# The group norm's scale and shift, moved from ScalarE to GpSimd, in a four-layer attention kernel

**Profile.** How to read it: one execution, slowest core, us unless ns; L and a number is a source line. 1 busy time by engine, 2 the same in 40 slices (tenths; PEclk the granted TensorE clock), 3 DMA queues, 4 the chain that set the end, 5 groups by cost and what they waited for, 6 DMA issues and landing times.

```text
span 2303.3 us, 41605 instructions
## 1 busy us (share of the span) xinstructions
PE 2156.2 (94%) x16748; PEld 1154.2 (50%) x16748; DVE 1688.6 (73%) x3104; ACT 1471.8 (64%) x1722; POOL 379.9 (16%) x517
## 2 busy tenths in 40 slices
PE   5999999999999999999999999999999988999999
PEld 3443343434633367333663347633475334745888
DVE  6898898889688866787678876788767965672433
ACT  1566677767477754778448774587646875477555
POOL 3101101220121211112110211202111030021121
PEclk7899999999999999999999999999999999999999
DMA  5403132231221303031130402304031040000000
GB/s 135 83 12 88 35 75 63 41 79 16 55 48 43 52 20 78 16 66 29 49 63 2 93 1 52 61 2 92 2 83 20 2 88 6 6 6 1 6 6 19
DMA packets 48591, 97.46 MB, mean 42 GB/s; under 512 B 7824, under 2 KB 10640, under 8 KB 48272
## 3 DMA queue, kind: packets, MB, share of 16 engines
q1 hardware_dynamic: 48400, 94.81, 20.0%
HBM read 55.98 MB, written 37.75 MB: 41 GB/s over the span
## 4 chain that ended last, share of the span: by engine, by line
PE 72%; DVE 18%; issue 4%; ACT 3%; DMA 1%; POOL 1%; SPq 0%; POOLq 0%; ACTq 0%; DVEq 0%
PE outs L1335 17%; PE work L1281 15%; DVE part_max L1073 13%; PE outs L1375 10%; PE pairs L1353 8%; PE pairs L1309 6%; PE pairs L1197 5%; PE work L1206 5%; PE pairs L1206 3%; ACT probs L962 2%; PE work L1203 1%; DVE o_turn L1085 1%; DVE stats L1011 1%; DMA q_stack<-shift_parts 1%; DVE neg_max L1105 1%
## 5 line engine op out<-in xcount | busy, mean ns | idle before, releaser
L1073 DVE TENSOR_REDUCE part_max<-work 128x1 f32<-128x512 f32 x2048 | 1284.1, 680 | 244.2 <-PE work L1281 239.2
L962 ACT ACTIVATE probs<-pairs 128x1024 f32<-128x1024 f32 x1024 | 1004.4, 1022 | 374.0 <-PE pairs L1309 361.6
L1281 PE MATMUL work<-k_stack,q_stack 62*128 62x512 f32 x2048 | 729.1, 463 | 32.7 <-DVE part_max L1073 25.7
L1309 PE MATMUL pairs<-q_stack,k_stack 64*128 64x512 f32 x2048 | 607.7, 441 | 20.7 <-DMA q_stack<-shift_parts 10.4
L1335 PE MATMUL outs<-probs,v_heads 128*32 128x256 f32 (+1 forms) x5448 | 591.8, 499 | 6.2 <-DVE o_turn L1085 6.1
L1281 PEld LDWEIGHTS work<-k_stack,q_stack 62*128 62x128 f32 x2048 | 317.4, 188 | 555.8 <-DVE part_max L1073 408.1
L1105 DVE TENSOR_REDUCE neg_max<-pairs 128x1 f32<-128x1024 f32 x128 | 156.6, 1223 | 254.1 <-PE pairs L1353 254.0
L1309 PEld LDWEIGHTS pairs<-q_stack,k_stack 64*128 64x128 f32 x2048 | 274.6, 187 | 76.3 <-ACT probs L962 51.8
L969 ACT ACTIVATE probs<-pairs,neg_max 128x1024 f32<-128x1024 f32 x128 | 142.8, 1115 | 241.2 <-DVE neg_max L1105 241.2
L1375 PE MATMUL outs<-v_full,probs 128*128 128x128 f32 x2048 | 259.6, 280 | 4.8 <-issue 4.8
L1375 PEld LDWEIGHTS outs<-v_full,probs 128*128 128x128 f32 x2048 | 242.4, 192 | 37.5 <-issue 34.3
(11 more groups left out here) (126 smaller groups left out, 1122.0 us busy)
## 6 DMA issues: line engine op xcount, KB each, us to landing
k_scratch<-parts SPq DMA_DIRECT2D x64, 256.0 KB
q_scratch<-parts SPq DMA_DIRECT2D x64, 256.0 KB
k_stack<-k_scratch SPq DMA_DIRECT2D x64, 256.0 KB, 7.1
q_stack<-q_scratch SPq DMA_DIRECT2D x64, 256.0 KB, 9.7
k_stack<-k_scratch SPq DMA_DIRECT2D x64, 128.0 KB, 8.4
q_stack<-q_scratch SPq DMA_DIRECT2D x64, 128.0 KB, 10.6
q_stack<-shift_parts SPq DMA_DIRECT2D x256, 4.0 KB
tmp<-x SPq DMA_DIRECT2D x7, 512.0 KB, 3.4
```

The lines of the kernel that those rows point to most:

```text
L962: nc.scalar.activation(probs[:, plan.prob[u], 2 * n:2 * n + 2, :], pairs[:, plan.half["pair", t], :, :], ACT.Exp, scale=HEAD_SCALE).then_i ...
L1073: nc.vector.tensor_reduce(part_max[:, r % 2, column:column + 1], bank_of(("tile", r, n)), AX_X, ALU.max, negate=True).then_inc(tile_max, 1)
L1281: nc.tensor.matmul(bank_of(("tile", r, n)), qs[rows, i, a, heads, P * t:P * (t + 1)], ks[rows, i, keys, heads, :], start=True, stop=True). ...
L1309: last = nc.tensor.matmul(pairs[:, plan.half["pair", t], half, :], ks[rows, i, key // QT, first + n, P * (key % QT):P * (key % QT + 1)], q ...
```

**Old kernel.**

| | before |
|---|---|
| median of 3 runs | 2293.45 us (2292.23 to 2298.7) |
| the profiled execution | 2305.12 us, span 2303.3 us |
| TensorE matmuls busy | 2156.2 us, 94% |
| VectorE busy | 1688.6 us, 73% |
| ScalarE busy | 1471.8 us, 64% |
| GpSimd busy | 379.9 us, 16% |
| chain that ended last | PE 72%, DVE 18%, issue 4%, ACT 3%, DMA 1%, POOL 1% |
| mean granted TensorE clock | 0.981 |

**Task.**

```python
def group_norm(x, scale, bias):          # 16 groups in block 0, 32 in blocks 1 and 3
    xg = x.reshape(b, h, w, GROUPS, c // GROUPS)
    mean = jnp.mean(xg, axis=(1, 2, 4), keepdims=True)
    var = jnp.var(xg, axis=(1, 2, 4), keepdims=True)
    xg = (xg - mean) * jax.lax.rsqrt(var + EPS)
    return xg.reshape(b, h, w, c) * scale + bias

xn = group_norm(x, gn_scale, gn_bias)
q, k, v = ...                            # xn @ w_qkv (+ b_qkv), by heads
attn = softmax(q @ k.T * hd ** -0.5)
out = attn @ v
x = x_or_xn + out @ w_out + b_out        # the skip is x in blocks 0, 2, 3 and xn in block 1
```

**Change tried.** The apply is issued by GpSimd, as a `tensor_scalar` with a multiply and an add, and no longer by ScalarE as an `activation`. It stands at the same place in the plan. It waits for the same count of `gn_step`, and raises the same semaphore `h_ready`; the tiles, the factors and their values are the same.

```diff
@@ in @block.gpsimd
+                def apply(layer, i):
+
+                    pool.wait_ge(gn_step, GN_STEPS * (plan.gn[layer, i] + 1))
+                    nc.gpsimd.tensor_scalar(h_of(layer, i), normed_of(layer, i), gscale[:, :], gshift[:, 1:2],
+                                            ALU.mult, ALU.add).then_inc(h_ready, 1)
+
...
                         inverse_root(layer, i)
                         if name == "gn2":
                             scale_and_shift(layer, i)
+                    elif name == "apply":
+                        apply(layer, i)
                     elif name in SPLIT:
                         split(name, layer, i)
@@ in @block.scalar
                 def chunk(item):
                     _, name, layer, i = item
                     kind, half = kind_of(name), half_of(name)
-                    if kind == "apply":
-                        act.wait_ge(gn_step, GN_STEPS * (plan.gn[layer, i] + 1))
-                        nc.scalar.activation(h_of(layer, i), normed_of(layer, i), ACT.Identity,
-                                             bias=gshift[:, 1:2], scale=gscale[:, :]).then_inc(h_ready, 1)
                     if kind not in TAKEN_BY_ACT:
                         return
```

**Forecast.** TensorE, busy 94% and fed by ScalarE and VectorE, was taken as the bound. Of at most 9.7 us on the path, 70 to 80%, about 7 us, less little for the start, gave 2286.5 us, range 2283 to 2293.

**Outcome.** Change in run time: -0.49%.

The kernel takes 2286.02 us after the change (median of 20 runs, 2283.49 to 2292.81) and 2297.31 us before it (median of 20, 2292.23 to 2304.1): a ratio of 0.9951, 95% interval 0.9942 to 0.996, or 11.3 us less.

The account below looks back on a forecast made before the run.

Parts of the forecast that it names:

- Which way, and how much: Whole kernel: about 7 us less, 2286.5 us; chances faster by over 0.3% 0.50, within 0.3% 0.45, slower 0.05.
- The cause: Around 785.87 us: ScalarE's apply between two exponentials frees half the pairs buffer late; score products at 788.07 us wait 0.50 us.
- What GpSimd pays: Each apply on GpSimd: about 1.2 us for one 128x1024 input, no more than its two-input addition's 2.37 us.
- The loss of 0 to 1.1 us in each of the two serial norms at the start: Before the attention starts, two norms stand in line; each was to lose 0 to 1.1 us with GpSimd's apply.
- Slack on GpSimd and no harm to VectorE: GpSimd is busy 16%; an output scaling may wait once or twice; slowed VectorE or a long op could give 2300 us.
- At most 9.7 us lie on the path: TensorE's waits: 14 of 18 for exponentials, 8.9 us, plus 0.8 us for the applied tile; the rest of ScalarE's 30 us hidden.
- 70 to 80% come back: Share of the 9.7 us returned, about 7 us, since VectorE's maxima are the next limit (44 waits, 25.7 us).

**Why the prediction was right, and where its sum was off.**

**Which way, and how much: right.** The forecast was 2286.5 us and faster, from 2283 to 2293 us; 2286.02 us was measured, against 2297.31 us before. The nearness is mostly luck. The forecast took 7 us off a median of 3 runs, 2293.45 us; the median of 20 runs is 2297.31 us and the gain 11.3 us. The start lay 3.9 us too low and the gain 4.3 us, and the two cancel.

**The cause: right, and shown.** The prediction said that the apply stands between two exponentials on ScalarE, delays the release of the next exponential's half of the score buffer, and that TensorE waits for that. With the applies left on GpSimd and a useless operation of the same size put in their place on ScalarE, the kernel took 2302.22 us, a ratio of 1.0013 to the kernel before (at equal granted clock 0.2 us more than it), and TensorE's waits for those exponentials rose from 1.7 to 10.3 us (10.2 us before the change). With GpSimd held back until ScalarE would have begun, the ratio was 0.9967 against 0.9951, and at the same granted clock of 0.984 only 1.5 us of the gain were lost, 1.0 of them in one wait for the input. So the 11.3 us are won because ScalarE's 1.24 us no longer stand in line with the exponentials; the earlier input of the projections gives about 1 us of them, in one norm (block 1, image 0), where TensorE had waited 0.80 us for it.

**What GpSimd pays: right.** The prediction took 1.2 us from its copy of half the size, at most 2.37 us; it is 1.20 us. The Trainium skill (GPSIMD Engine Reference, Engine selection) has GpSimd at roughly the line rate for one input, and about twice as slow as VectorE for two. For one input the trace agrees: 1.20 us, beside 1.22 us for VectorE's maxima over a tile of the same size, read from PSUM. For two, GpSimd's addition of that size takes 2.37 us; no run here times VectorE at it. The loss of 0 to 1.1 us in each of the two serial norms at the start did not come: TensorE's first wait is 3.0 us for either engine.

**Slack on GpSimd and no harm to VectorE: right.** With every apply done twice by GpSimd the kernel still took 2285.45 us. VectorE's one wait for an output scaling is 2.1 us before and after, so no wait for one grew behind an apply. VectorE's maxima took 680 ns before and 681 ns after. By the Trainium skill (SBUF — State Buffer, Who interferes with whom) an instruction of VectorE with at most one SBUF input and in no two-port mode does not contend with GpSimd; the maxima read PSUM alone, and the trace agrees.

**"At most 9.7 us lie on the path": wrong.** This is the term that was mis-sized: 11.3 us were won. It was the sum of the waits that the trace names as waits for exponentials (8.9 us) or for the applied tile (0.8 us). Two things were missed. First, a stall costs more than its idle time. In block 0, images 5 to 7, the wait was 0.86 us and the time won 1.1 us, and TensorE was busy 2.38 us for what takes 2.13 us otherwise; the delayed score products then ran alone, not beside others. Two more norms (block 1, images 1 and 2) won 0.25 and 0.23 us with no wait at that place at all. Second, a wait carries the name of the last engine in its chain. Image 4 of block 0 won 1.14 us where no wait for an exponential stood; TensorE waited 1.19 us for VectorE to read the turned maxima, and VectorE for ScalarE's copy of them, which stood behind the apply. These four lines of the kernel before show it: ScalarE's apply, its copy behind the next exponential, VectorE's wait for that copy, TensorE's wait for VectorE.

```profile
708.22 1.23 ACT L902 ACTIVATE h<-x,gshift,gscale 128x1024 f32<-128x1024 f32 x1
710.25 0.24 ACT L941 CAST shift_parts<-work 16x128 fp32r<-16x128 f32 x1
710.53 0.28 DVE L1065 TENSOR_TENSOR shift_parts<-work,shift_parts 16x128 fp32r<-16x128 f32 x1 [1.64 <-ACT shift_parts L941]
710.86 0.49 PE L1281 MATMUL work<-k_stack,q_stack 62*128 62x512 f32 x1 [1.19 <-DVE shift_parts L1065]
```

The same chain can end in a DMA: in block 1, image 1 such a copy came 1.1 us late, and TensorE waited 0.41 us for the transfer behind it. How much of the further 0.82 us won there is the change's stays open, as a kernel that left this apply on ScalarE won as much.

**"70 to 80% come back": wrong as a flat share.** What comes back depends on the place. Four norms of block 1, with a wait of 0.28 us each, returned nothing: it was lost again within 10 us (10.00 us before, 9.99 after), where TensorE came early, waited 0.23 us for VectorE's maxima and was busy 0.32 us longer. Elsewhere the time won was mostly more than the wait (0.63 us for 0.50, 1.1 for 0.86); the longest waits gave back somewhat less (0.82 for 1.09, 1.13 for 1.32), and in block 3, image 4, the 1.02 us won were lost again at a DMA behind them, for which TensorE waited 1.13 us longer than before. With only nine of the 24 applies moved, at norms across which the changed kernel had gained nothing on the one before, the ratio was 1.0004 with four waits fewer. Both errors made the forecast gain too small: too small a base, and too large an idea of what VectorE holds back outside these four places.

**What to carry to other kernels.**

Where one engine's line is nearly full in each period (1.94 of 2.13 us here), a small operation that has slack elsewhere is best moved off it; ask what the queue behind it releases, not how busy the engine is on average (64% here). To size the gain, do not add up only the waits that name the engine: follow waits with another engine's name back through their own waits, add what overlapped work loses when one partner comes late, and strike the places where the next limit is just behind. Compare two traces at the same instruction, place by place; that separates the change from the clock and the DMAs, which made about half of the 21.6 us between the two profiles here. Lay a third trace beside them, of a kernel that leaves the place unchanged: it showed that 0.82 us of one step need not be the change's.

**What the runs showed of the hardware that was not expected.**

- TensorE's busy time for the same 19 matmuls rose from 2.13 to 2.38 us when one pair of products came 0.86 us late and no longer ran beside the other row half's products. A stall of TensorE shows in part as busy time. That this is the lost overlap was read from the starts in the traces and not isolated in a run.
- GpSimd's multiply and add of 128x1024 float32 by two factors per partition takes 1.20 us, a little less than ScalarE's 1.24 us. The first of them ran from 13.35 us while VectorE filled a tile, and took 1.19 us.
- ScalarE's operation of that size with an 8-bit output took 1.235 us, as long as the one with a float32 output: here the width of what is written made no difference.
- The mean granted clock of a run lay between 0.979 and 0.987, and went with the time: in the kernel before 2302.0 us at 0.981 (median of 2) and 2292.8 us at 0.987 (median of 3). That spread, 9 us, is nearly as large as the effect of the change.
